# One-hot columns built by ScalarE in two edge stages, and a chain laid out with a head on each of 16 lanes in one of them

### Which function is being tuned?

```python
# third layer (4 heads of 64; the edges sorted by dst)
scores = jnp.einsum('ehd,ehd->eh', Q[dst], K[src] + 0.2 * rel[:, None, :]) / D ** 0.5
ex = jnp.exp(scores - segment_max(scores, dst)[dst])
agg = segment_sum(ex[:, :, None] / segment_sum(ex, dst)[dst][:, :, None] * V[src], dst)
# fourth layer (16 heads of 8 for the scores, of 16 for the values; the edges sorted by src)
qe = q[s] * SCALE + (edge_attr @ Wq_rpe + bq_rpe).reshape(e, H, D)
ke = k[t] + (edge_attr @ Wk_rpe + bk_rpe).reshape(e, H, D)
compat = jnp.einsum('ehd,ehd->eh', qe, ke)
out = segment_sum(v[t] * _segment_softmax(compat, s, n)[..., None], s)
```

### Which lines change?

The one-hot columns `hot` of the third and fourth layers are no longer made by VectorE with one comparison for eight tiles, twice in a group. ScalarE makes them, from |place - node| by eight activations of 125 columns and one Relu(1 - x) over 1000 columns, twice in a group. In the fourth layer (`attributes`) the chain's row lies on 16 partitions, one head on each, with 32 elements instead of 512 on one. A multiplication by a mask (`spread`) and two matmuls bring the ends there; two matmuls, a multiplication by the mask and a reduction bring the carries back. The sixteen loads of links in a group become one load that is repeated over the lanes.

```diff
-            links = [r.sb(f"links{h}", [1, heads * links_n + 1]) for h in slots]
-            joins = [r.sb(f"joins{h}", [1, 2]) for h in slots]
+            lanes, lane_heads = (heads, 1) if attributes else (1, heads)
+            links = [r.sb(f"links{h}", [lanes, lane_heads * links_n + 1]) for h in slots]
+            joins = [r.sb(f"joins{h}", [lanes, 2]) for h in slots]
...
-            line, line_to, line_most = (r.sb(n, [1, heads, links_n]) for n in ("line", "line_to", "line_most"))
-            held, held_most = r.sb("held", [1, heads]), r.sb("held_most", [1, heads])
-            shrink, factor = r.sb("shrink", [1, heads]), r.sb("factor", [1, heads])
-            at_last, not_last = r.sb("at_last", [1, NP]), r.sb("not_last", [1, NP])
+            line, line_to, line_most = (r.sb(n, [lanes, lane_heads, links_n]) for n in ("line", "line_to", "line_most"))
+            held, held_most = r.sb("held", [lanes, lane_heads]), r.sb("held_most", [lanes, lane_heads])
+            shrink, factor = r.sb("shrink", [lanes, lane_heads]), r.sb("factor", [lanes, lane_heads])
+            at_last, not_last = r.sb("at_last", [lanes, NP]), r.sb("not_last", [lanes, NP])
...
+                own_tile = r.sb("own_tile", [rows, size])
+                head_of, row_of_head = r.sb("head_of", [rows, sets, heads]), r.sb("row_of_head", [heads, sets, rows])
+                spread, picked = r.sb("spread", [rows, sets, 2, size]), r.sb("picked", [rows, sets, 2, size])
+                carry = r.sb("carry", [rows, sets, 2])
+                factors = r.sb("factors", [heads, heads])
...
+            if attributes:
+                ends_ps = turn_ps[0:heads, 0:links_n]
+                carries_ps = turn_ps[0:rows, 256:256 + sets * links_n].rearrange("p (b w) -> p b w", b=sets)
+            else:
+                ends_ps = turn_ps[0:1, 0:2 * sets * rows]
+                carry_ps = [turn_ps[0:rows, 256 + 2 * b:258 + 2 * b] for b in range(sets)]
...
-                    for k in range(heads):
+                    for k in range(lane_heads):
                         sp.dma_start(links[h][:, links_n * k + 1:links_n * (k + 1)],
-                                     e.chain[:, bass.ds(links_n * n + 1, links_n - 1)]).then_inc(flags_in[h], 16)
-                    sp.dma_start(joins[h][:, 0:1], e.chain[:, bass.ds(links_n * n, 1)]).then_inc(flags_in[h], 16)
+                                     bc(e.chain[:, bass.ds(links_n * n + 1, links_n - 1)], (lanes, links_n - 1)))\
+                          .then_inc(flags_in[h], 16)
+                    sp.dma_start(joins[h][:, 0:1], bc(e.chain[:, bass.ds(links_n * n, 1)], (lanes, 1)))\
+                      .then_inc(flags_in[h], 16)
...
+                def build(n, q):
+                    if n > 0:
+                        act.wait_ge(summed, size * (n - 1) + 8 * (q + 1))
+                    for k in range(8 * q, 8 * (q + 1)):
+                        nc.scalar.activation(hot[:, k, :], self.places[:], ACT.Abs,
+                                             bias=e.local[:, size * n + k:size * n + k + 1], scale=-1.0).then_inc(apart, 1)
+                    act.wait_ge(apart, size * n + 8 * (q + 1))
+                    nc.scalar.activation(hot[:, 8 * q:8 * (q + 1), :], hot[:, 8 * q:8 * (q + 1), :], ACT.Relu,
+                                         bias=1.0, scale=-1.0).then_inc(hot_ready, 1)
...
                 def group(i, h, n, warm, last):
+                    if not additive:
+                        build(n, 0)
...
-                        nc.scalar.activation(factor[:], shrink[:], ACT.Exp).then_inc(factored, 1)
+                        if attributes:
+                            nc.scalar.activation(factor[:], shrink[:], ACT.Exp).then_inc(factor_made, 1)
+                            act.wait_ge(factor_made, n)
+                            nc.scalar.activation(factors[:], self.ident[0:heads, 0:heads], ACT.Copy, scale=factor[:, 0:1])\
+                                .then_inc(factored, 1)
+                        else:
+                            nc.scalar.activation(factor[:], shrink[:], ACT.Exp).then_inc(factored, 1)
                     act.wait_ge(args_ready, n + 1)
                     nc.scalar.activation(other[h][:, :, width:cell].rearrange("p g (m h) -> p m h g", h=heads),
                                          args[:], ACT.Exp).then_inc(weights_ready, 1)
                     if not isinstance(n, int) or n + 2 < count:
                         index(n + 2, h)
                     if attributes:
+                        build(n, 1)
                         return
                     act.wait_ge(weights_ready, n + 1)
                     for k in range(size):
                         if additive and k % 4 == 3:
                             continue
+                        if not additive and k == 8:
+                            build(n, 1)
...
-                    pe.wait_ge(scanned, sets * (n + 1))
+                    pe.wait_ge(chosen if attributes else scanned, n + 1)
                     pe.sem_inc(passed, 1)
-                    for k, slot in enumerate((0, SLOT - 1)):
+                    if attributes:
                         for b in range(sets):
-                            at = rows * (sets * k + b)
-                            ins = nc.tensor.matmul(ends_ps[:, at:at + rows], most[:, b, slot:slot + 1],
+                            ins = nc.tensor.matmul(ends_ps, head_of[:, b, :], spread[:, b].rearrange("p k g -> p (k g)"),
+                                                   start=(b == 0), stop=(b == sets - 1))
+                    else:
+                        for k, slot in enumerate((0, SLOT - 1)):
+                            at = rows * k
+                            ins = nc.tensor.matmul(ends_ps[:, at:at + rows], most[:, 0, slot:slot + 1],
                                                    self.ident[0:rows, 0:rows], start=True, stop=True)
                     ins.then_inc(ends_out, 1)
                     if had:
                         sums(past, past_h, range(size - tail + 2, size - tail + 4))
                     pe.wait_ge(lined, n + 1)
                     pe.sem_inc(passed, 1)
-                    for b in range(sets):
-                        line_of = line_most[:, rows_heads * b:rows_heads * (b + 1), :].rearrange("a h k -> a (h k)")
+                    if attributes:
+                        for b in range(sets):
+                            ins = nc.tensor.matmul(carries_ps[:, b, :], row_of_head[:, b, :], line_most[:, 0, :],
+                                                   start=True, stop=True)
+                    else:
+                        line_of = line_most[:].rearrange("a h k -> a (h k)")
                         for k in range(2):
-                            ins = nc.tensor.matmul(carry_ps[b][:, k:k + 1], line_of[:, k::2], ones[:, 0:1],
+                            ins = nc.tensor.matmul(carry_ps[0][:, k:k + 1], line_of[:, k::2], ones[:, 0:1],
                                                    start=True, stop=True)
                     ins.then_inc(carried, 1)
...
-                        nc.tensor.matmul(factor_ps, at_last[:], factor[:], start=True, stop=False)
-                        nc.tensor.matmul(factor_ps, not_last[:], ones[:], start=False, stop=True).then_inc(factor_out, 1)
+                        nc.tensor.matmul(factor_ps, at_last[:], (factors if attributes else factor)[:], start=True, stop=False)
+                        nc.tensor.matmul(factor_ps, not_last[0:1, :], ones[:], start=False, stop=True).then_inc(factor_out, 1)
...
+                if attributes:
+                    own.fire(nc.vector.memset(head_of[:], 0.0))
+                    own.fire(nc.vector.tensor_reduce(own_tile[:], self.ident[:].rearrange("p (h g) -> p g h", g=size), AX.X, ALU.add))
+                    own.join()
+                    for b in range(sets):
+                        some = slice(rows_heads * b, rows_heads * (b + 1))
+                        own.fire(nc.vector.tensor_reduce(head_of[:, b, some], self.ident[:].rearrange("p (h g) -> p h g", g=size),
+                                                         AX.X, ALU.add))
+                        own.fire(nc.vector.tensor_copy(row_of_head[:, b, :].rearrange("a (h g) -> a h g", g=size),
+                                                       bc(self.ident[0:heads, some].unsqueeze(2), (heads, rows_heads, size))))
...
-                        if u == 5:
-                            build(n, 0)
...
+                    if attributes:
+                        dve.wait_ge(scanned, sets * (n + 1))
+                        tt(spread[:], bc(most[:, :, 0:SLOT:SLOT - 1].unsqueeze(3), (rows, sets, 2, size)),
+                           bc(own_tile[:].unsqueeze(1).unsqueeze(1), (rows, sets, 2, size)), ALU.mult).then_inc(chosen, 1)
...
-                    whole = heads * links_n
+                    whole = lane_heads * links_n
...
+                    if attributes:
```

(36 more changed lines are left out.)

### What does the profiler show before the change?

The page is one execution under the profiler, slowest core; times in us unless marked ns, Lnnn a source line. Parts: engine busy times, 40 slices in busy tenths (PEclk is TensorE's granted clock), DMA queues, the critical chain, the costliest instruction groups (busy, mean ns, idle before and its releaser), DMA issues. The chain is left out here.

```text
span 6947.8 us, 73015 instructions
## 1 busy us (share of the span) xinstructions
PE 4250.8 (61%) x19528; PEld 3203.6 (46%) x19528; DVE 3642.6 (52%) x9098; ACT 1437.5 (21%) x4548; POOL 3186.0 (46%) x2990
## 2 busy tenths in 40 slices
PE   3444466519537763446955878732699237787765
PEld 3443344317424443445743444422588115555554
DVE  7684366721144434662226898954011238888833
ACT  2120255402100011101112545411222000000010
POOL 0481577436547740765723555502675314444400
PEclk9999677659856566558976787865899668888877
DMA  2211444216523320111114656510566334444300
GB/s 75 86 63 61 112 131 129 63 25 206 154 77 103 103 62 5 20 18 33 25 41 137 172 171 178 167 45 19 152 204 200 74 104 111 122 120 122 100 8 27
DMA packets 437422, 664.85 MB, mean 96 GB/s; under 512 B 175509, under 2 KB 308858, under 8 KB 434735
## 3 DMA queue, kind: packets, MB, share of 16 engines
q0 software_dynamic: 153952, 354.45, 19.6%
q1 hardware_dynamic: 262274, 287.63, 13.3%
q10 hardware_dynamic: 20800, 18.09, 0.9%
HBM read 598.14 MB, written 61.67 MB: 95 GB/s over the span
## 5 line engine op out<-in xcount | busy, mean ns | idle before, releaser
L1656 POOL DMA_INDIRECT L3g_edges_other<-L3g_table,L3g_edges_picks x416 | 428.4, 1030 | 576.5 <-PE L3g_edges_sum_ps L1798 271.7
L1656 POOL DMA_INDIRECT L2g_edges_other<-L2g_table,L2g_edges_picks x416 | 418.5, 1006 | 558.1 <-PE L2g_edges_sum_ps L1798 236.4
L1656 POOL DMA_INDIRECT L0g_edges_other<-L0g_other,L0g_edges_picks x416 | 428.1, 1029 | 239.5 <-issue 114.0
L1488 PE MATMUL L1g_edges_sum_ps<-L1g_edges_other,L1g_edges_hot 128*125 128x257 f32 x832 | 384.5, 613 | 195.4 <-DMA L1g_edges_other<-L1g_rows,L1g_edges_picks 115.4
L1464 POOL DMA_INDIRECT L1g_edges_other<-L1g_rows,L1g_edges_picks x416 | 407.4, 979 | 196.0 <-issue 111.2
L1733 ACT ACTIVATE L2g_edges_other<-L2g_edges_other 128x64 f32<-128x64 f32 x1664 | 399.9, 333 | 0.1
L875 POOL DMA_INDIRECT L1f_gat_edges_other<-L1f_gat_other,L1f_gat_edges_record x256 | 251.6, 983 | 309.8 <-DMA L1f_gat_edges_record<-gate_records 228.7
L1488 PEld LDWEIGHTS L1g_edges_sum_ps<-L1g_edges_other,L1g_edges_hot 128*125 128x125 f32 x832 | 220.4, 292 | 358.9 <-DMA L1g_edges_other<-L1g_rows,L1g_edges_picks 212.4
L1522 DVE TENSOR_TENSOR L1g_sums<-L1g_sums,L1g_edges_sum_ps 125x257 f32 x416 | 175.8, 423 | 301.6 <-PE L1g_edges_sum_ps L1488 290.8
L1798 PE MATMUL L2g_edges_sum_ps<-L2g_edges_other,L2g_edges_hot 128*125 128x260 f32 x832 | 320.3, 507 | 20.2 <-DVE all_XT L1951 14.6
L1798 PE MATMUL L0g_edges_sum_ps<-L0g_edges_other,L0g_edges_hot 128*125 128x264 f32 x832 | 293.6, 496 | 54.9 <-DVE all_XT L1951 37.3
(11 more groups left out here) (901 smaller groups left out, 10177.6 us busy)
## 6 DMA issues: line engine op xcount, KB each, us to landing
L2f_experts_tiles_w1s<-in_L_ffn_W SPq DMA_DIRECT2D x34, 1024.0 KB
L2f_experts_tiles_w2s<-in_L_ffn_W SPq DMA_DIRECT2D x34, 1024.0 KB
L0f_experts_tiles_w1s<-in_L_ffn_W SPq DMA_DIRECT2D x34, 512.0 KB
L0f_experts_tiles_w2s<-in_L_ffn_W SPq DMA_DIRECT2D x34, 512.0 KB, 4.3
L2g_edges_kinds<-to_dst_types SPq DMA_DIRECT2D x26, 512.0 KB
L0g_edges_hot_t<-to_dst_local_rows SPq DMA_DIRECT2D x13, 1000.0 KB
L2g_edges_hot_t<-to_dst_local_rows SPq DMA_DIRECT2D x26, 500.0 KB
L3g_edges_hot_t<-to_src_local_rows SPq DMA_DIRECT2D x26, 500.0 KB
```

What stands on the lines that cost most here:

```text
L1488: nc.tensor.matmul(sum_ps[k % 4][:], hot[h][:, k, :], other[h][:, k, :], start=True, stop=True)\
L1656: pool.indirect_dma_start(other[h][:, k, 0:rows_w], None, table, bass.IndirectOffsetOnAxis(ap=picks[h][:, k:k + 1], axis=0)).then_inc(gath ...
```

### How long did it take before?

| what | value |
|---|---|
| time, median of 3 (lowest to highest) | 6943.75 us (6938.97 to 6951.70) |
| profiled execution, its time and its span | 6949.53 us, 6947.8 us |
| third layer's stage, 3760 to 4560 us: busy us of PE / VectorE / ScalarE / GpSimd in 800 us, granted clock | 623.3 / 708.5 / 413.9 / 387.7, 0.80 |
| one group of it, 4000.0 to 4030.5 us | 23.7 / 28.1 / 16.1 / 16.1, 0.83 |
| fourth layer's stage, 5740 to 6600 us: the same in 860 us | 682.3 / 741.6 / 35.9 / 397.6, 0.85 |
| one group of it, 6000.0 to 6034.2 us | 27.2 / 29.7 / 1.5 / 16.6, 0.85 |
| fourth layer: TensorE waits in the chain for VectorE's scan of the row, 5800 to 6580 us | 57.5 us in 23 times |
| fourth layer: VectorE's copy of the row, 1 x 512 elements | 0.68 us, 26 times |
| third layer: ScalarE waits for the arguments of the exponential, in the group at 4000 us | 3.80 us |

### What did the forecast say?

VectorE and TensorE were taken to alternate in the fourth layer, VectorE gapless in scoring. 25 x (2.8 + 1.1) = 98 us plus 27 us in the third layer made 125 us off 6943.75, rounded to 6820 us, range 6785 to 6870.

### Faster or slower?

The kernel now needs 2.4% less time.

The changed kernel takes 6776.96 us (6769.75 to 6782.57, four runs) against 6947.31 us for the kernel before in the same set: a ratio of 0.9756, 95% interval 0.9739 to 0.9773. It is 170 us faster, outside the forecast's range (6785 to 6870).

The account below looks back on a forecast made before the run.

Parts of the forecast that it names:

- The build behind the arguments: Both layers, second one-hot build of a group: a 1.52 us wait for the first look-up follows, so removing it saves nothing.
- the chain gets 2.8 us shorter in a group: Fourth layer, chain between groups: one head on each lane was to save about 2.8 us in each of 25 groups.
- the 2.35 that copy and scans were to give: Fourth layer's chain: the row's copy and two scans, 3.1 us on one partition, were to become 0.75 us on lanes.
- the saving of 0.8 us: Fourth layer's chain: TensorE's matmuls drop from eight to four, estimated to save 0.8 us a group.
- The 0.5 us: Fourth layer's chain: the new multiplication and reduction behind the carries were to add about 0.5 us a group.
- the build amid scoring comes off whole: Both layers, build in VectorE's gapless scoring stretch: moving it was to save about 1.1 us a group.
- ScalarE takes a build in about 3.5 us and keeps up: ScalarE: eight activations and a Relu near 3.5 us, 7 a group, fitting its third-layer waits of 10.58 and 3.80 us.

### Why the prediction fell short

The kernel is 170 us faster where 125 us were forecast, and lies below the range. A "build" is the making of the one-hot columns of eight tiles; there are two in a group, one amid the scoring and one behind the arguments of the exponential. The "lanes" are the chain's row, one head on each of 16 partitions. The main cause of the measured time is the fourth layer's edge stage, 869 to 729 us, with three parts that were measured one on top of the other: the lanes alone, with both builds left on VectorE, took the kernel from 6944.69 to 6856.06 us (89 us), the build amid scoring on ScalarE to 6819.1 us (37 us more), the build behind the arguments to 6776.96 us (42 us more). Each of these times is good to about 12 us, by the interval of its ratio. In the fourth layer's stage alone these steps are 869, 778, 752 and 729 us.

**The build behind the arguments is followed by a wait of 1.52 us for TensorE's look-up, so that taking it away saves nothing: this step of the prediction failed.** With only this build put back on VectorE the changed kernel took 42 us more: in the traces 24 in the fourth layer's stage, 10 in the third's, and 8 ahead of both, where the two kernels hardly differ. The wait was read as slack of 1.52 us against the look-up, the matmuls that fetch the queries and keys of the next group's first edges. Half of it is not: 0.75 us stand between VectorE's last multiplication and the first key (VectorE's first product of the next group) also where TensorE is early, 0.60 us of it a register load of block numbers that counts as no busy time. And the other 0.77 us were slack only against look-ups at a granted clock of 0.50, which followed the 2.52 us that TensorE had stood still for the scans. These lines of the kernel before show the stand-still, the stretch from the turning back of the maxima to the first key (4.43 us, clock 0.50), and the register loads (ns, least, median, most):

```profile
6008.73 1.07 PE L1859 MATMUL L3g_edges_turn_ps<-L3g_edges_ones,L3g_edges_line_most 1*128 1x1 f32 x8 [2.52 <-DVE L3g_edges_line_most L2061]
6012.71:6017.14 4.43, 4.43 (x18) 3.33 (x17) 2.56 (x6) 0.66 (x2) 2.83 (x3) 0.50 0.58 142
L1942 DVEq TENSOR_LOAD <-L3g_to_src_blocks x52: 593/596/605, 5739.4 to 6608.9; - x52
```

The same change shortened those scans, and the clock rose to between 0.72 and 1.00 over the first 2.2 us of that stretch. That the stand-still matters to the clock is shown by a run of the kernel before with matmuls that nobody reads put into the wait: the clock of the stretch was then 1.00 in every group. From there on VectorE's own row set the first key: 4.17 us behind the turning back of the maxima with the build, and at full clock 3.13 us without. At half clock the step was right: with the builds moved and the old scans kept, 9 of 24 groups still took 4.44 us at 0.50, just as before. In the other 15 the clock over those first 2.2 us was higher, 0.70 to 1.00, though TensorE had stood still as long; what places the low clock within a group stays open.

The Trainium skill, "DMA: Bandwidth & Descriptors", section "Latency and other measured facts", gives a register load (`tensor_load`) a floor of about 600 ns. The trace agrees: 0.60 us in front of the first key, in the kernel before and after.

**That the chain gets 2.8 us shorter in a group was right in its direction and too small.** With the lanes alone the group fell from 34.32 to 30.62 us, 3.7 us; the chain, from the first transpose of the scores to the turning back of the maxima, by 3.3 us of that, the stretch behind it and scoring by 0.2 each. From the copy of the row to the carries, where the copy, the scans and the small operations between them stand, 2.27 us came off, near the 2.35 that copy and scans were to give. The rest of the chain gave 1.0 us, where 0.8 us saved by TensorE's fewer matmuls, less 0.5 us for the multiplication and the reduction behind the carries, left 0.3. The mis-sized term is the saving of 0.8 us. Those matmuls took 55.8 us of TensorE in the stage before and 25.0 us after, 1.2 us a group. The 0.5 us was no mistake: multiplication and reduction take VectorE from 6050.92 to 6051.42 us in one group, and they are not free, as the last sums of the group before now wait for VectorE's additions, which stand behind them. TensorE's sums in the fourth layer's stage, before and after:

```profile
L1798 PE MATMUL L3g_edges_sum_ps<-L3g_edges_other,L3g_edges_hot 128*125 128x272 f32 x831 | 285.0, 478 | 6.1 <-DVE L3g_edges_other L1965 4.1 <-DVE all_XT L1951 1.8
L1832 PE MATMUL L3g_edges_sum_ps<-L3g_edges_other,L3g_edges_hot 128*125 128x272 f32 x831 | 274.2, 459 | 37.4 <-DVE all_XT L2003 24.6 <-DVE L3g_edges_other L2017 12.5
```

The wait for additions grew from 1.8 to 24.6 us. A better clock covered it: from the carries to the turning back of the maxima the old layout took 4.09 us at 0.74, the lanes alone 3.69 us at 1.00, but the old layout with the idle matmuls 3.48 us, also at 1.00. In the first stretch of the chain the clock fell instead, from 0.63 to 0.53. How much of the 1.0 us is matmuls and how much is clock was not taken apart further. Over the stage the lanes gave 91 us where 70 were forecast.

**That the build amid scoring comes off whole, 1.1 us a group in either layer, held in the fourth layer, nearly**: scoring went from 17.67 to 16.73 us, the stage by 26 us (27 forecast). In the third layer it was too much: there the scoring stretch fell by 0.8 us (medians 18.88 us with both builds on VectorE and 18.06 us with this one moved), and the stage by 17 us in the traces before and after, both builds together. A trace of this stage is good to some 10 us only: three with both builds on VectorE took 788, 791 and 800 us, two with both on ScalarE 758 and 770. Part of what came off was given back in the chain: the stretch from the carries to the turning back of the maxima grew from 3.65 to 4.19 us on average, at a granted clock of 0.60 instead of 0.83, while scoring had 0.92 instead of 0.85; the stage's mean stayed at 0.80. Why the clock falls there stays open.

**That ScalarE takes a build in about 3.5 us and keeps up was right**: 2.41 + 1.04 us, and in the third layer it still waits for the chain (4.33 us in one group); TensorE's sums waited 6.6 us in all for ScalarE there, against 4.9 us before. The Trainium skill, "ScalarE: Activation LUTs", section "What ACT_TABLE_LOAD costs", puts an activation with a pointer for its bias at about 280 ns + 0.833 ns an element; for 125 elements that is an estimate of 384 ns. The trace agrees: the median of one is 384 ns, and eight in a row overlap to 0.30 us each.

So the 125 us were short by 19 us for the lanes (89 where 70 were forecast) and by 42 us for the second build, and long by 18 us for the first build in both layers (37 where 55 were forecast): 168 us in sum, against 6944.69 us for the kernel before. The parts hold for this order of adding them: the builds moved alone, with the old chain, gave 69 us.

### What carries over to other kernels?

A wait ahead of an instruction is slack only for what the named engine will still take after the change: if the change also speeds that engine, find the second limit, by adding up the own row of the waiting engine with its register loads, which no busy time shows. Here two limits lay 0.27 us apart: behind the turning back of the maxima the first key came at 4.44 us by TensorE at half clock and at 4.17 us by VectorE with its build. Lifting the clock alone showed the 0.27 us, taking the build away at half clock showed nothing, and both together showed 1.3 us. A short serial row on one partition can be worth spreading over lanes even if the way there costs a multiplication and a reduction: here these took 0.5 us, and the group was still 3.7 us shorter.

### What was not expected of the hardware?

Filling TensorE's wait for the scans with matmuls that nobody reads raised its granted clock where the look-ups follow (0.52 to 1.00 on average), and the time did not move (6943.31 against 6944.69 us): at the start of the chain the clock fell from 0.63 to 0.53 and that stretch took 0.6 us more. A clock that is lifted in one stretch of a loop has to be followed through the whole loop before it is counted as a gain.

A wait that the profile puts down to TensorE can be the waiting engine's own: in the kernel with the lanes alone the 0.75 us ahead of the first key are put down to a look-up that had ended 1.80 us before the key, and 0.60 us of them are VectorE's register load.

A scan on VectorE went from 1.21 us for 512 elements to 0.21 us for 32 on each of 16 partitions.
